# Sums over d moved to GpSimd, 20 dummy matmuls instead of 12, and one contraction placed earlier

**Profiler page.** The page is one execution under the profiler, slowest core; times in us unless marked ns, Lnnn a source line. Parts: engine busy times, 40 slices in busy tenths (PEclk is TensorE's granted clock), DMA queues, the critical chain, the costliest instruction groups (busy, mean ns, idle before and its releaser), DMA issues.

```text
span 108.3 us, 1350 instructions; the slowest of 8 cores (101.9 to 108.3 us)
## 1 busy us (share of the span) xinstructions
PE 98.2 (91%) x471; PEld 40.6 (37%) x471; DVE 81.8 (76%) x101; ACT 46.3 (43%) x68; POOL 69.4 (64%) x50
## 2 busy tenths in 40 slices
PE   4699999907999999989999999898997998999992
PEld 1299953304222324223333333232331332332880
DVE  4697999240444099999997999997999979995221
ACT  3139046002333099891099901399600691010131
POOL 4476378513261729999999999999995009990000
PEclk9999999995556999999999999999999999999999
DMA  1999306579998899999999999000000000000000
GB/s 33 171 254 300 123 6 76 39 209 213 263 267 144 229 242 245 244 248 244 245 241 250 256 296 214 3 3 0 0 6 0 0 0 0 0 0 0 0 6 0
DMA packets 6457, 13.72 MB, mean 127 GB/s; under 512 B 1553, under 2 KB 2530, under 8 KB 6450
## 3 DMA queue, kind: packets, MB, share of 16 engines
q1 hardware_dynamic: 5778, 12.78, 49.0%
q10 hardware_dynamic: 288, 0.75, 3.0%
q0 software_dynamic: 384, 0.10, 1.4%
HBM read 12.58 MB, written 1.05 MB: 126 GB/s over the span
## 4 chain that ended last, share of the span: by engine, by line
PE 58%; DVE 12%; ACT 10%; issue 7%; DMA 6%; POOL 5%; DVEq 0%; ACTq 0%
PE acc L533 38%; DVE z L941 9%; ACT xk L726 5%; POOL large_rows L407 5%; DMA large_rows<-tbl,idx 4%; PE acc L480 3%; DMA idx<-ids 3%; ACT xk_copy L741 2%; PE xk L496 2%; PE acc L505 2%; PE acc L515 2%; PE xk L462 2%; PE acc L634 2%; PE acc L496 2%; PE xk L480 2%
## 5 line engine op out<-in xcount | busy, mean ns | idle before, releaser
L941 DVE TENSOR_TENSOR z<-xk,x0rep 128x1024 f32<-128x1024 f32 x44 | 50.5, 1216 | 2.4 <-ACT xk L726 2.4
L533 PE MATMUL acc<-z,w_sb 128*64 128x512 f32 x196 | 47.7, 601 | 2.2 <-DVE z L941 2.2
L445 POOL TENSOR_TENSOR z_pool<-x0rep,xk_copy 128x1024 f32<-128x1024 f32 x20 | 46.8, 2371 | 0.3
L533 PEld LDWEIGHTS acc<-z,w_sb 128*64 128x64 f32 x196 | 13.4, 138 | 33.5 <-issue 18.8
L533 PE MATMUL acc<-z_pool,w_sb 128*64 128x512 f32 x92 | 23.5, 592 | 0.0
L726 ACT ACTIVATE xk<-xk_copy 32x1024 f32<-32x1024 f32 x14 | 14.3, 1019 | 14.5 <-DVE z L941 14.2
L407 POOL DMA_INDIRECT large_rows<-tbl,idx x12 | 11.5, 962 | 7.2 <-issue 2.7
L424 POOL TENSOR_TENSOR z_pool<-hots_and_lines 128x1024 f32<-128x1024 f32 x3 | 7.1, 2359 | 8.1 <-ACT hots_and_lines L696 4.8
L533 PEld LDWEIGHTS acc<-z_pool,w_sb 128*64 128x64 f32 x92 | 6.7, 137 | 13.0 <-issue 11.0
L741 ACT ACTIVATE xk_copy<-acc 64x512 f32<-64x512 f32 x16 | 9.4, 590 | 0.4 <-PE acc L533 0.2
L455 PE MATMUL acc<-ident_b 128*128 128x512 bf16 x23 | 6.7, 434 | 1.4 <-DVE ident_b L796 1.4
(11 more groups left out here) (86 smaller groups left out, 74.9 us busy)
## 6 DMA issues: line engine op xcount, KB each, us to landing
x0rep<-x_rows SPq DMA_DIRECT2D x14, 512.0 KB, 12.4
w_sb<-w SPq DMA_DIRECT2D x2, 512.0 KB, 16.1
x_rows<-rows_sb SPq DMA_DIRECT2D x8, 128.0 KB, 4.1
x0rep<-x_rows SPq DMA_DIRECT2D x4, 256.0 KB, 4.9
wt_sb<-wt SPq DMA_DIRECT2D x1, 512.0 KB, 17.9
hots_and_lines<-lines ACTq DMA_DIRECT2D x1, 480.0 KB, 7.6
hots_and_lines<-lines SPq DMA_DIRECT2D x1, 480.0 KB, 8.6
hots_and_lines<-lines ACTq DMA_DIRECT2D x1, 256.0 KB, 3.4
```

Of the source, the lines that this page charges most:

```text
L445: pool.tensor_mul(z_pool[:, (count - 1) % POOL_RING, :], x0rep[:, side, slot, :], xk_copy[:, side, :]).then_inc(z_pool_ready, 1)
L533: op = pe.matmul(bank[c * H:(c + 1) * H, :], weights, src[:, c * COLS:(c + 1) * COLS], start=first, stop=last)
L941: dve.tensor_mul(z[:, place_in_ring % RING, :], xk[:, turn, :], x0rep[:, side, slot, :]).then_inc(z_ready, 1)
```

**Old kernel.**

- time, median of 3 runs (lowest to highest): 110.03 us (109.97 to 110.27)
- the profiled execution's own time, its span on the slowest core (core 5): 110.06 us, 108.3 us
- spans of cores 0 to 7, us: 105.5, 103.7, 102.4, 107.0, 101.9, 108.3, 105.0, 106.1
- mean granted clock of cores 0 to 7: 0.968, 1.000, 1.000, 0.968, 1.000, 0.953, 0.967, 0.968
- busy share on core 5: TensorE 91%, VectorE 76%, GpSimd 64%, ScalarE 43%
- layer contractions (L533) from VectorE's products: TensorE idle before them: 2.2 us, all ended by the product
- layer contractions from GpSimd's products: TensorE idle before them: 0.0 us
- GpSimd's products in phases 2 to 5 (L445): 20 of 2,371 ns, 0.3 us idle before them
- VectorE's sums over d (L911): 3, 5.0 us in all

**Task.**

```
e = stack([tbl_m[ids[:, m]] for m in range(32)], axis=1)          # (1024, 32, 16)
x0 = xk = e
for W in (W0, W1, W2):                                            # each (32, h, 64)
    xk = relu(einsum('bmd,bhd,mhk->bkd', x0, xk, W))              # (1024, 64, 16)
    outs.append(sum(xk, axis=2))                                  # the sums over d
z = concatenate(outs + [dense_ctx], axis=1)                       # (1024, 208)
h = maximum(z @ W_top1 + b_top1, 0)
h = maximum(h @ W_top2 + b_top2, 0)
y = h @ W_top3
```

**Modification.** The dummies between the two halves of SHIFT_E become 20. `contract(0)` runs after the second turning instead of after `contract_squares`, and the PSUM banks are assigned anew (`bank_of`), so that its bank is free then; PICK_R and SHIFT_R2 of side A now go to the low pair of banks. VectorE's reductions and ScalarE's moves of the sums are gone: GpSimd adds the layer's output in halves, copies the half of the other partitions and joins, after its first product of phase 3 (layer 0), the first of phase 5 (layer 1) and the last of phase 5 (layer 2).

```diff
-WARM_UPS, WARM_FIELDS, WARM_ROWS = 5, 3, 12
+WARM_UPS, WARM_FIELDS, WARM_ROWS = 5, 3, 20
-RING, POOL_RING, ACCS = 6, 4, 3
+RING, POOL_RING, ACCS = 6, 4, 4
+def bank_of(n):
+    return (n + 2) % ACCS
-SUM_AT = {(3, 8): 0, (4, 8): 1, (5, 7): 2}
-JOIN_AT = {(4, 2): 0, (5, 2): 1, (5, 5): 2}
+SUM_AT = {(3, 1): 0, (5, 1): 1, (5, 5): 2}
...
+            def fold(dst, one, other, signal=folded):
+                if folds[0]:
+                    pool.wait_ge(folded, folds[0])
+                pool.tensor_add(dst, one, other).then_inc(signal, 1)
+                folds[0] += signal is folded
+
+            def sum_over_d(layer, products):
+                rows, others = (slice(H, P), slice(0, H)) if layer == 1 else (slice(0, H), slice(H, P))
+                wide = WIDE if layer < 2 else COLS
                 pool.wait_ge(z_pool_ready, products)
+                pool.wait_ge(acc_taken, 2 * layer + (2 if layer < 2 else 1))
+                src = layer_out[:, layer, 0:wide]
+                while wide > 2 * B:
+                    wide //= 2
+                    fold(partial[:, 0:wide], src[:, 0:wide], src[:, wide:2 * wide])
+                    src = partial[:, 0:wide]
+                fold(sums[:, layer, :], src[:, 0:B], src[:, B:2 * B])
+                pool.wait_ge(folded, folds[0])
+                pool.tensor_copy(moved[rows, layer, :], sums[others, layer, :]).then_inc(sums_moved, 1)
                 pool.wait_ge(sums_moved, layer + 1)
                 dst = in01[rows, :] if layer < 2 else in2[rows, :]
-                pool.tensor_add(dst, sums[rows, layer, :], moved[rows, layer, :]).then_inc(joined, 1)
+                fold(dst, sums[rows, layer, :], moved[rows, layer, :], joined)
...
-                if (n, own) in JOIN_AT:
-                    join_sums(JOIN_AT[n, own], count)
+                if (n, own) in SUM_AT:
+                    sum_over_d(SUM_AT[n, own], count)
...
-            pe.wait_ge(left_out, LEFT_OUT[0, Bs])
+            pe.wait_ge(left_out, LEFT_OUT[0, A])
             pe.wait_ge(rows_taken, len(GROUPS))
             pe.wait_ge(early_kept, 1)
             pe.wait_ge(large_laid, 1)
             turn_rows(1)
+            pe.wait_ge(w0_summed, 1)
+            contract(0)
             pe.wait_ge(rows_out, 2)
+            pe.wait_ge(left_out, LEFT_OUT[0, Bs])
             select(SHIFT_R, 1, (A, in_xk[0]), (Bs, in_xk[1]))
-            pe.wait_ge(z_ready, Z0_COUNT[0, EE])
-            select(PICK_R, 1, (A, high_acc))
             pe.wait_ge(z_ready, Z0_COUNT[1, EE])
+            select(PICK_R, 1, (A, low_acc))
...
-            select_both((A, SHIFT_R2, high_acc), (Bs, PICK_R, in_xk[1]))
-            pe.wait_ge(w0_summed, 1)
-            contract(0)
+            select_both((A, SHIFT_R2, low_acc), (Bs, PICK_R, in_xk[1]))
             contract(1)
...
-                act.activation(moved[dst, layer, :], sums[src, layer, :], ACT.Copy).then_inc(sums_moved, 1)
...
-                dve.tensor_reduce(sums[:, layer, :], layer_out[:, layer, 0:wide].rearrange("p (d b) -> p b d", b=B),
-                                  AX_X, ALU.add).then_inc(summed, 1)
```

More of the change, by code:

```diff
@@ L216, in build @@
         sums = sb("sums", [P, len(w_sb) + 1, B])
+        partial = sb("partial", [P, COLS])
         moved = sb("moved", [P, len(w_sb), B])
@@ L225, in build @@
         xk = stack.enter_context(nc.psum_tensor("xk", [P, TURNS, WIDE], F32))
[L226 to L230, removed]
+        acc = stack.enter_context(nc.psum_tensor("acc", [P, ACCS, COLS], F32))
+        in_xk = [xk[:, turn, :].rearrange("p (k c) -> p k c", c=COLS) for turn in range(TURNS)]
+        turned_rows = [acc[:, 2, :], in_xk[0][:, 0, :]]
+        low_acc, high_acc = acc[:, 0:2, :], acc[:, 2:4, :]
+        right0 = {(A, EE): high_acc, (Bs, EE): low_acc, (A, ER1): in_xk[0], (A, RR): in_xk[0], (A, ER2): low_acc}
         number_banks = [xk[:, t // BLOCKS, t % BLOCKS * COLS:(t % BLOCKS + 1) * COLS] for t in range(BANKS)] + [acc[:, 2, :]]
@@ L249, in pick_bank @@
             if q == 0 and table < FIRST_HALF:
-                return acc[:, ACCS, :]
+                return acc[:, ACCS - 1, :]
             return number_banks[q - 2] if q in (2, 3) else acc[:, q % 2, :]
@@ L297, in build @@
         acc_taken = sem("acc_taken")
-        summed = sem("summed")
+        folded = sem("folded")
         sums_moved = sem("sums_moved")
@@ L424, in _ @@
                 pool.tensor_mul(z_pool[:, count - 1, :], left0[:, LEFT_HALF[tile], Bs, :], right_b).then_inc(z_pool_ready, 1)
-            def join_sums(layer, products):
-                rows = slice(H, P) if layer == 1 else slice(0, H)
-                pool.wait_ge(z_pool_ready, products)
+            folds = [0]
+            def fold(dst, one, other, signal=folded):
[6 more added lines that the diff above has]
+                wide = WIDE if layer < 2 else COLS
+                pool.wait_ge(z_pool_ready, products)
+                pool.wait_ge(acc_taken, 2 * layer + (2 if layer < 2 else 1))
[7 more added lines that the diff above has]
+                pool.tensor_copy(moved[rows, layer, :], sums[others, layer, :]).then_inc(sums_moved, 1)
                 pool.wait_ge(sums_moved, layer + 1)
                 dst = in01[rows, :] if layer < 2 else in2[rows, :]
-                pool.tensor_add(dst, sums[rows, layer, :], moved[rows, layer, :]).then_inc(joined, 1)
+                fold(dst, sums[rows, layer, :], moved[rows, layer, :], joined)
                 pool.wait_ge(joined, layer + 1)
@@ L495, in select @@
                         rows = slice((side * BLOCKS + c) * M, (side * BLOCKS + c + 1) * M)
-                        op = pe.matmul(dst[:, c * COLS:(c + 1) * COLS], picks[rows, what, :], rows_sb[rows, k, :],
+                        op = pe.matmul(dst[:, c, :], picks[rows, what, :], rows_sb[rows, k, :],
                                        start=True, stop=True)
@@ L504, in select_both @@
                         rows = slice((side * BLOCKS + c) * M, (side * BLOCKS + c + 1) * M)
-                        op = pe.matmul(dst[:, c * COLS:(c + 1) * COLS], picks[rows, what, :], rows_sb[rows, 1, :],
+                        op = pe.matmul(dst[:, c, :], picks[rows, what, :], rows_sb[rows, 1, :],
                                        start=True, stop=True)
@@ L514, in contract_squares @@
                         rows = slice((side * BLOCKS + c) * M, (side * BLOCKS + c + 1) * M)
-                        pe.matmul(acc[c * H:(c + 1) * H, side, :], w0_sq_sb[rows, :], squares[rows, :],
-                                  start=True, stop=False)
+                        pe.matmul(acc[c * H:(c + 1) * H, bank_of(side), :], w0_sq_sb[rows, :], squares[rows, :],
+                                  start=side == Bs, stop=False)
             def contract(k):
@@ L521, in contract @@
                 layer, side = PHASES[n]
-                bank = acc[:, n % ACCS, :]
+                bank = acc[:, bank_of(n), :]
                 mine = [j for j, s in enumerate(STEPS) if s[0] == n]
-                first, last = layer > 0 and k == mine[0], k == mine[-1]
+                first, last = n != 1 and k == mine[0], k == mine[-1]
                 if who == "pool":
@@ L555, in _ @@
             for _ in range(WARM_FIELDS):
-                turn_over(acc[:, ACCS, :])
+                turn_over(acc[:, ACCS - 1, :])
             pe.wait_ge(picks_made, 1)
@@ L615, in _ @@
             h1_bank = [xk[:, m // 2, m % 2 * COLS:m % 2 * COLS + B] for m in range(F1 // P)]
-            h2_bank = [acc[:, m, 0:B] for m in range(F2 // P)]
+            h2_bank = [acc[:, bank_of(2 + m), 0:B] for m in range(F2 // P)]
             pe.wait_ge(top_in, 16 * N_TOP_LOADS + 16)
@@ L637, in _ @@
                         op.then_inc(h2_made, 1)
-            y_bank = acc[0:1, ACCS, 0:B]
+            y_bank = acc[0:1, bank_of(4), 0:B]
             pe.wait_ge(h2_act, 1)
@@ L680, in take_left @@
             def take_left(half, side, src):
-                act.activation(left0[:, half, side, :], src, ACT.Copy).then_inc(left_out, 1)
+                act.activation(left0[:, half, side, :].rearrange("p (k c) -> p k c", c=COLS), src, ACT.Copy).then_inc(left_out, 1)
             act.wait_ge(gathered[0], 16 * len(GATHERS[0]))
@@ L695, in keep_right_of_b @@
             def keep_right_of_b():
-                act.activation(right_b, in_xk[1], ACT.Copy).then_inc(right_kept, 1)
+                act.activation(right_b.rearrange("p (k c) -> p k c", c=COLS), in_xk[1], ACT.Copy).then_inc(right_kept, 1)
             take_rows_turned(1)
@@ L701, in _ @@
             act.wait_ge(selected, SEL_LEFT_RA)
-            take_left(1, A, high_acc)
+            take_left(1, A, low_acc)
             act.wait_ge(selected, SEL_LEFT_RB)
@@ L706, in fill_first_at_once @@
             def fill_first_at_once(n):
-                bank = acc[:, (n - 2) % ACCS, :]
+                bank = acc[:, bank_of(n - 2), :]
                 act.wait_ge(step_done, STEP_END[n - 2])
@@ L746, in evacuate @@
```

(31 more changed lines are left out.)

**Predicted.** TensorE (91% busy) was taken to bound the kernel, the slowest core being set by its clock. 110.0 - 4.2 (clock) - 0.7 (contraction) - 2 (VectorE waits) + 1 (stall) = 104.1; predicted 104.6 us as other cores may take over, range 103.0 to 107.2.

**After the run.** New time over old: 0.9665, so faster.

The changed kernel takes 106.29 us (median of 4 runs, 105.98 to 106.71) against 110.15 us before in the same comparison; the ratio is 0.9665 (95% interval 0.9592 to 0.9737). Ratios leave out executions in which a die was disturbed or that ran more than 1.5% above the fastest of their kernel, which drops some executions of the kernel before that were long only because cores lost their clock, so a ratio can differ from that of two medians. The profiled execution took 106.71 us, its span on the slowest core (core 6) is 104.9 us.

A forecast was written before the change was run, and what follows sets the result against it.

The forecast's parts named there:

- The clock: On core 5, from the second turning through the first four contractions: 13.5 us against core 1's 9.3; keeping the clock saves about 4.2 us.
- the early contraction: Behind the second turning: the contraction put there fills the 0.7 us in which TensorE waits for turned rows, saving 0.7 us.
- the sums: Phases 3 to 5: VectorE loses 5.0 us of sums, up to 2 us come back; GpSimd's sums stall TensorE about 1 us.
- The gap on core 5: Before the second turning: eight more dummies take about 1.8 us and shrink TensorE's 2.52 us idle time to about 0.7 us.
- The stall of about 1 us in phase 3: GpSimd's sum, copy and join, estimated at 3.4 us, exceed a slack of 2.5 us, so TensorE stalls about 1 us.
- The other side: Some core's clock falls despite longer dummies and GpSimd's sums, 5 us each, stall every phase and last join: about 111 us; slower 0.04.
- The last join: At the kernel's end: GpSimd's last join should end about 1.5 us before the last contraction.

**Why the prediction was right, and which terms were not.**

**Outcome.** The forecast was 104.6 us in a range of 103.0 to 107.2; the kernel took 106.29 us, 3.9 us less than before where about 5.4 were forecast. Direction, range and the two mechanisms held; the sizes of the terms did not add up as they were added. The clock was put at 4.2 us and brought about 2, the early contraction at 0.7 us and did not show in the time, the sums at 1 us net and brought 1.85; that these errors have opposite signs helped the time into the range, and that part is luck.

**Main cause.** Two parts, neither clearly the larger. The first is the clock: on a chip where the kernel before took 109.49 us, 20 dummies alone gave 107.49 us, 2.0 us less, and every core then showed a granted clock of 1.0. The second is the sums: with the dummies there and the contraction in its old place, moving the sums from VectorE to GpSimd gave 105.64 us on the same chip, another 1.85 us. The mean time over the cores from the second turning, the four transposes that wait for the last gather, to the end fell alike, from 82.2 to 80.6 us and on to 78.9 us (the first of these on another chip). By the ratios to the kernel before the sums weigh more: 0.988 with the dummies alone, 0.9667 with both. With the contraction early and the dummies kept, putting the sums back on VectorE gave 107.80 us and a mean of 80.0 us from the turning to the end, against 78.6 us in the changed kernel.

**The clock, forecast 4.2 us: right in its stretch, oversized for the time.** On core 5 of the kernel before, the slowest, TensorE idled 2.52 us ahead of the second turning and its clock stood at 0.50, the lower of its two levels, 1.2 GHz, from about 24.2 to 34.4 us; from the turning to the selects behind the fourth contraction it took 13.41 us. A core at 1.0, which is 2.4 GHz, took 9.26 us. That is the 4.15 us of the forecast. The Trainium skill ("TensorE: Matmul & The Clock Gate", Part 1) has it that idleness drops the matmul clock to half and that activity gives it back; the trace agrees on these two cores, with 0.50 after 2.52 us idle and 1.00 after 0.71 us. The step that failed is the next one, which took all 4.2 us off the slowest core's time. Four of the five cores that lost the clock lost only 3.0 us in that stretch (12.2 against 9.26 us), so the next in line, core 3, had less to gain. And a core that comes to phase 3 sooner can find a slot of x0rep (the copies of e's rows that the products read, which arrive by DMA) not yet there: with the dummies alone, core 5 took 81.7 us from the turning to the end against 84.2 before, 2.5 us less and not 4.2, as GpSimd waited 4.98 us for the slot and TensorE then 1.11 us for GpSimd. Where TensorE did not wait so, the loss came back whole: two cores took 79.9 and 80.0 us. And when the core with the lost clock is no longer last, another with a late gather or late x0rep is, as core 6 in the profile after, which turned last (25.71 us) and waited 1.28 us for x0rep. The gap on core 5 closed altogether where 0.7 us was forecast to be left, because in that execution its dummies also began 0.75 us later (18.54 us against 17.79).

**The sums, forecast 2 us back and 1 us of new stall: near for a free core, partly by luck, and too small for the slow ones.** The stall of about 1 us in phase 3 came as forecast: the sum takes 3.6 us against an estimated 3.4, and with x0rep early enough on all cores TensorE waits 1.02 to 1.07 us on every one. Three things were missed. First, of the 2.2 us that TensorE had waited for VectorE's products, 0.56 us is a wait in phase 2, before any sum is made, which the changed kernel still has, so at most 1.6 us could come back. Second, in the kernel before TensorE already stalled in phase 3 on cores that kept the clock (0.94 us on core 1), and x0rep made that stall: GpSimd idled 3.7 us there for a slot, just where the sum was then put, so on such cores the sum costs next to nothing. Third, a wait of TensorE costs more than the idle time shown. Between a core with VectorE's sums and one with GpSimd's, both without a wait for x0rep in GpSimd, the stretch from the selects behind the fourth contraction to the top layers shrank by 1.29 us, while the idle time shrank by 0.49 us (2.08 to 1.59) and the waits from five to two: (1.29 - 0.49) / 3 gives about 0.27 us for each restart, an estimate from one pair of cores. The rows account for most of it: while nothing waits, groups of four contractions start 0.86 us apart though each lasts 1.03 us, and a wait loses that overlap of 0.17 us. So the sums brought 1.3 us on a core not held by x0rep (79.3 to 78.0 us from turning to end) and 1.7 us in the mean of all cores with the contraction in its old place. GpSimd is the slower engine for this work; the Trainium skill ("GPSIMD Engine Reference", section 4.1, Engine selection) puts it at about half of VectorE's speed on elementwise work with two inputs, and the trace agrees: a product of 128x1024 takes it 2,371 ns, VectorE 1,216 ns. It paid all the same, because in phases 3 to 5 TensorE's waits had been ended by VectorE's products, and GpSimd had time to spare except in phase 3. That VectorE's time is what counts, and not ScalarE's three moves of 308 ns that went as well, is read from what ended these waits and was not tried.

**The contraction behind the turning, forecast 0.7 us: real in its stage, not seen in the time.** The stage became 0.6 us shorter (9.27 to 8.67 us). With the contraction put back, most cores took 78.6 to 78.9 us from turning to end; with it early, 78.0 us where x0rep was in time, but up to 79.4 us where it was not. The time was 105.64 us with it put back, and 106.29 and 105.14 us with it early, on other chips. Whether it is worth anything in the time stays open. It has a second effect that was not forecast: with only 12 dummies, but the contraction early, the kernel took 106.47 us, and a core that had idled 1.97 us kept its clock. Both fill TensorE around the same gap, so their worth cannot be added. Over all executions with 12 dummies and the early contraction 10 of 40 cores showed a mean clock below 0.99, mostly 0.983 or 0.984; in the kernel before on that chip it was 41 of 104, mostly 0.952 to 0.968. That it is the contraction and not another difference between those kernels was argued from its place, not tried alone.

**The other side.** That the clock would fall in spite of 20 dummies, with GpSimd stalling TensorE in every phase, did not happen: no core fell below 0.999 in any listed execution of the changed kernel, and TensorE waited for GpSimd once, in phase 3. The last join was done about 1 us before the last contraction (core 4: 92.76 against 93.7 us), where 1.5 us was forecast.

**What to carry to other kernels.**

Take a clock loss from the same stretch at both levels, but follow the core on to the next thing that arrives by its own schedule, here a stream of transfers, before taking the whole of it off the time: what the core gains ahead of a late arrival is in part given back as a wait. When work is moved to a slower engine, look for where that engine already waits, and count a wait removed from the bounding engine as its idle time and a restart. For a time set by the slowest of several cores, compare the cores from the same event on, since that separates when they start a stage from how long they need for it.

**What the runs showed of the hardware.**

The length of the idle time did not decide the clock by itself. In the kernel before, a core lost its clock after 1.13 us of idle time ahead of the turning (core 0, mean 0.968) and another kept it after 1.55 us (core 4, 1.000); with the contraction early and 12 dummies, one kept it after 1.97 us. Nor did the clock always fall in the idle time: on four of the five cores that lost it in the kernel before, it fell 2.0 to 2.3 us after the turning had begun, with TensorE at work again, and stayed low for 6.8 to 6.9 us.

The Trainium skill ("TensorE: Matmul & The Clock Gate", Part 1) tells of a current limit that takes a die to 13/16 of the clock once three of its cores run dense matmuls. No run here shows it: with TensorE busy with f32 matmuls for 91% of the slowest core's span, all eight cores of the changed kernel show a mean granted clock of 1.000; here the measurement decides.
